# The fused score pass takes a negated minimum, and the row maxima are no longer negated in an operation of their own

## The diff under test

The fused pass multiplies the masked scores by -1 and reduces with the minimum, so that `masked` holds the negated scores and `row_min` the negated maximum. The exponential undoes the sign with its scale, takes `row_min` as its bias, and waits for `max_ok` itself. The negation, its wait and the semaphore `neg_max_ok` are gone. The diff leaves out the declarations.

```diff
@@ def exps(i, j, chunks=range(KC)):
-                    wait(act, neg_max_ok, i * G * KC + (j * KC + c + 1))
+                    wait(act, max_ok, i * G * KC + (j * KC + c + 1))
                     for h in range(c * R, (c + 1) * R):
                         last = act.activation(prob[:, j % 2, h, :], masked[:, j % 2, h, :], ACT.Exp,
-                                              bias=neg_max[:, j % 2, h:h + 1], accum_out=row_sum[:, j % 2, h:h + 1])
+                                              bias=row_min[:, j % 2, h:h + 1], scale=-1.0, accum_out=row_sum[:, j % 2, h:h + 1])
                     last.then_inc(exp_ok, 1)
@@ def maxima(i, j, chunks=range(KC)):
                         last = dve.tensor_tensor_reduce(masked[:, j % 2, h, :], ps[:, r, c * P:(c + 1) * P], mask[:, j, :],
-                                                        1.0, -3.0e38, ALU.add, ALU.max, row_max[:, j % 2, h:h + 1])
+                                                        -1.0, 3.0e38, ALU.add, ALU.min, row_min[:, j % 2, h:h + 1])
                     last.then_inc(max_ok, 1)
-                    wait(dve, max_ok, i * G * KC + (j * KC + c + 1))
-                    dve.tensor_scalar(neg_max[:, j % 2, c * R:(c + 1) * R], row_max[:, j % 2, c * R:(c + 1) * R], -1.0, None,
-                                      ALU.mult).then_inc(neg_max_ok, 1)
```

More of the change, by code:

```diff
@@ L136, in graph_layer @@
         masked = sb("masked", [P, 2, HEADS, S])
-        row_max = sb("row_max", [P, 2, HEADS])
-        neg_max = sb("neg_max", [P, 2, HEADS])
+        row_min = sb("row_min", [P, 2, HEADS])
         prob = sb("prob", [P, 2, HEADS, S])
@@ L178, in graph_layer @@
                              "oT_hi_ok"))
-        xT_lo_ok, v_a_ok, max_ok, neg_max_ok, inv_ok, x2T_lo_ok, h_lo_ok, pT_b_ok, oT_lo_ok, x2_ok, y_ok = (
-            sem(n) for n in ("xT_lo_ok", "v_a_ok", "max_ok", "neg_max_ok", "inv_ok", "x2T_lo_ok", "h_lo_ok",
+        xT_lo_ok, v_a_ok, max_ok, inv_ok, x2T_lo_ok, h_lo_ok, pT_b_ok, oT_lo_ok, x2_ok, y_ok = (
+            sem(n) for n in ("xT_lo_ok", "v_a_ok", "max_ok", "inv_ok", "x2T_lo_ok", "h_lo_ok",
                              "pT_b_ok", "oT_lo_ok", "x2_ok", "y_ok"))
```

## The computation

```python
nx = _layernorm(x, ln1_g, ln1_b)
q, k, v = (nx @ W + b).reshape(B, S, HEADS, HEAD_DIM)   # for Wq, Wk, Wv
scores = jnp.einsum('bqhd,bkhd->bhqk', q, k) / np.sqrt(HEAD_DIM)
scores = jnp.where(adj_mask[:, None, :, :], scores, NEG)
attn = jax.nn.softmax(scores, axis=-1)
x = x + (jnp.einsum('bhqk,bkhd->bqhd', attn, v).reshape(B, S, H) @ Wo + bo)
mlp = jax.nn.gelu(_layernorm(x, ln2_g, ln2_b) @ W1 + b1, approximate=False) @ W2 + b2
return x + mlp
```

## The kernel as it stood

| What | us |
|---|---|
| median of 3 runs | 799.44 |
| profiled execution, its own time | 801.03 |
| its span in the trace | 799.2 |
| TensorE busy | 751.8 (94%) |
| VectorE busy | 567.9 (71%) |
| ScalarE busy | 547.1 (68%) |
| GpSimd busy | 366.4 (46%) |
| the 512 fused passes, line 689, VectorE | 117.2, 285 ns each |
| the 128 negations, line 693, VectorE | 170 ns each (median) |
| the 512 exponentials, line 543, ScalarE | 198.9, 393 ns each |
| TensorE waiting for `oT_lo`, 84 to 735 us | 7.2 in 14 waits |
| TensorE waiting for `prob_n`, 84 to 735 us | 5.0 in 14 waits |
| TensorE waiting for `pT`, 84 to 735 us | 3.4 in 14 waits |
| ScalarE waiting for the negated maxima, whole span | 7.0 in 2 waits |

### Its profile

One profiled execution on the slowest core, in us unless ns is written; L12 is line 12 of the kernel. 1 busy time (PEld: TensorE's weight loads), 2 busy tenths in 40 slices (PEclk: granted clock), 3 DMA queues, 4 the chain that ended last, 5 costly groups with the idle time before them and its releaser, 6 DMA issues.

```text
span 799.2 us, 20304 instructions
## 1 busy us (share of the span) xinstructions
PE 751.8 (94%) x6380; PEld 663.0 (83%) x6380; DVE 567.9 (71%) x2407; ACT 547.1 (68%) x1628; POOL 366.4 (46%) x380
## 2 busy tenths in 40 slices
PE   3958999999999999999999999999999999999988
PEld 3847888888888888888888888888888888888878
DVE  5376778777776777777787777778777777876663
ACT  3534958768495876849587684958768594866853
POOL 3254454535445453544545354454535445453230
PEclk9868999999999999999999999999999999999989
DMA  6101001010100001010000101000010100000000
GB/s 196 36 1 31 9 21 30 20 36 13 43 7 20 29 20 36 13 43 7 23 26 20 36 13 43 7 25 25 20 36 13 43 7 27 22 20 9 14 14 27
DMA packets 31763, 21.49 MB, mean 27 GB/s; under 512 B 12800, under 2 KB 31488, under 8 KB 31744
## 3 DMA queue, kind: packets, MB, share of 16 engines
q1 hardware_dynamic: 28656, 21.11, 8.5%
q10 hardware_dynamic: 3088, 0.14, 0.3%
HBM read 12.86 MB, written 8.39 MB: 27 GB/s over the span
## 4 chain that ended last, share of the span: by engine, by line
PE 52%; issue 15%; POOL 11%; DVE 10%; ACT 10%; DMA 1%; ACTq 0%; DVEq 0%; POOLq 0%
PE ps L250 25%; PE ps L393 11%; ACT prob L543 7%; POOL x_hat L903 7%; PE ps L320 5%; POOL prob_n L922 4%; PE ps L330 3%; DVE st L633 3%; PE ps L257 3%; PE ps L303 1%; PE ps L412 1%; DMA g2c<-in_L_gnn_ln_g 1%; DVE oT_lo L708 1%; ACT oT_hi L554 1%; ACT x2T_hi L522 1%
## 5 line engine op out<-in xcount | busy, mean ns | idle before, releaser
L922 POOL TENSOR_TENSOR prob_n<-prob,inv_sum 128x512 f32<-128x512 f32 x128 | 131.9, 1042 | 243.9 <-DVE inv_sum L700 243.9
L543 ACT ACTIVATE prob<-masked,neg_max 128x128 f32<-128x128 f32 x512 | 198.9, 393 | 7.2 <-DVE neg_max L693 7.0
L393 PE MATMUL ps<-w_hi,h_hi 128*128 128x256 f32 x480 | 141.2, 294 | 0.0
L393 PE MATMUL ps<-w_lo,h_hi 128*128 128x256 f32 x480 | 135.6, 282 | 0.0
L393 PE MATMUL ps<-w_hi,h_lo 128*128 128x256 f32 x480 | 135.4, 282 | 0.0
L903 POOL TENSOR_SCALAR x_hat<-x_in,mv,rstd 128x256 f32<-128x256 f32 x62 | 89.1, 1448 | 80.4 <-DVE rstd L665 80.4
L689 DVE CUSTOM_DVE_ANT_0 masked<-ps,mask 128x128 f32<-128x128 f32 x512 | 117.2, 285 | 7.1 <-PE ps L303 7.1
L734 DVE TENSOR_TENSOR h_lo<-h_f,h_hi 128x512 fp32r<-128x512 f32 (+1 forms) x136 | 88.6, 660 | 35.9 <-ACT h_hi L566 30.7
L250 PE MATMUL ps<-x2T_hi,w_hi 128*128 128x512 f32 (+1 forms) x272 | 104.9, 388 | 1.7 <-ACT x2T_hi L522 0.7
L250 PE MATMUL ps<-x2T_hi,w_lo 128*128 128x512 f32 (+1 forms) x272 | 103.2, 381 | 0.0
L564 ACT ACTIVATE h_f<-ps,ff_bias 128x512 f32<-128x512 f32 (+1 forms) x136 | 96.0, 706 | 4.7 <-PE ps L250 4.5
(11 more groups left out here) (94 smaller groups left out, 1652.3 us busy)
## 6 DMA issues: line engine op xcount, KB each, us to landing
x_in<-in_x SPq DMA_DIRECT2D x16, 512.0 KB, 3.6
out<-y_out SPq DMA_DIRECT2D x64, 128.0 KB, 1.7
adj_in<-in_adj SPq DMA_DIRECT2D x16, 64.0 KB, 3.2
stage_b<-in_L_gnn_W SPq DMA_DIRECT2D x1, 1024.0 KB, 9.5
stage_c<-in_L_gnn_W SPq DMA_DIRECT2D x1, 1024.0 KB, 11.1
stage_a<-in_L_gnn_Wq SPq DMA_DIRECT2D x1, 256.0 KB, 5.3
stage_a<-in_L_gnn_Wk SPq DMA_DIRECT2D x1, 256.0 KB, 7.1
stage_a<-in_L_gnn_Wv SPq DMA_DIRECT2D x1, 256.0 KB, 7.4
```

What stands on the lines that cost most here:

```text
L393: last = pe.matmul(ps[:, WB, 0:H], *passes[n], start=(n == 0), stop=(n == 3 * FC - 1))
L543: last = act.activation(prob[:, j % 2, h, :], masked[:, j % 2, h, :], ACT.Exp, bias=neg_max[:, j % 2, h:h + 1], accum_out=row_sum[:, j % 2 ...
L922: nc.gpsimd.tensor_tensor(prob_n[:, j % 2, hs, :], prob[:, j % 2, hs, :], inv_sum[:, j % 2, hs].unsqueeze(2).broadcast_to([P, R, S]), ALU. ...
```

## Expected

The prediction took TensorE to bound the loop, with nothing gained in its 14 rounds and about 1 us in the first group: 799.4 - 1.0 = 798.4 us, between 796.4 and 800.9.

## Measured

The edit hardly moved the run time (-0.42%).

The changed kernel takes 795.27 us (median of 12 runs, 794.17 to 797.06), the kernel before 798.73 us (12 runs beside it, 796.84 to 800.53). The ratio is 0.9958 with a 95% interval of 0.9947 to 0.9970: faster by 0.42%, 3.4 us (2.4 to 4.2).

A forecast was written before the change was run, and what follows sets the result against it.

The forecast's parts named there:

- I expect nothing from the 14 loop rounds: Loop rounds: removing eight negations a round gains nothing, as TensorE bounds the loop and none of its waits is for negated maxima.
- The forecast for the negations in the loop: Loop: the first negation of a graph delays TensorE's weight load; the others end before other waits; 0 us gained.
- one of its readings: Second scores: TensorE's weight load waits 0.17 us for maxima; the gain is used up in a 0.26 us wait for `x2T_hi`.
- The other reading: Ahead of the `prob_n` wait: ScalarE's last row sum at 424.28, not the negation at 424.23, sets the inverse at 424.31 us.
- The first group: First group, no MLP to hide behind: negations of 0.43, 0.18 and a third of like size on the chain, about 1 us.
- The costs of the altered operations: Fused pass and exponential: cost what they cost before, since neither reads nor writes more elements.
- the rival: Fused pass 60 ns slower in each of 512 passes, about 804 us; slower by over 0.3% got 0.12.

## Afterwards

### Why the prediction was wrong

The change made the kernel 0.42% faster (3.4 us, interval 2.4 to 4.2), where about 1 us and a time within 0.3% of before were forecast. The sum also started from 799.44 us, the median of three runs; twelve gave 798.73, so 0.7 us of the distance to the forecast 798.4 is the base's.

**The main cause is not an operation but an address.** With the negations went a tile of 64 bytes per partition, so the hidden layer, the stationary operand of the down projection, began 64 bytes lower, no longer at a multiple of 128. Its 1,440 matmuls up to the last group then took 291, 279 and 279 ns instead of 294, 282 and 282. Moving the hidden layer by 64 bytes with every negation kept (and behind it only tiles that TensorE doesn't read) gave a ratio of 0.9953 and the same 279 ns; moving the tiles ahead of it instead gave 0.9983 (0.9961 to 1.0006) and 283 ns; moving it by 128 bytes gave 281 to 282 ns in one run; making the whole change with the old addresses kept gave 0.9982 and 282 ns.

**The step that failed: "I expect nothing from the 14 loop rounds", because only the operations of the diff were priced.** The rounds went from 651.35 to 649.84 us in all, and with the move alone, all negations kept, to 649.14. The sum had no term for tiles that move when a declaration goes, and so kept the time of instructions that the diff doesn't name.

**How 2.5 ns become 0.1 us.** From start to start the down projection's matmuls went from 119.5 to 117.0 ns. A round has 96 of them, so 0.24 us. Half of them come ahead of TensorE's wait for `prob_n` (the scaled probabilities), which ScalarE's exponentials set, and that wait took it up: it grew from 5.0 to 6.5 us in 14 rounds. The other half, 0.12 us, lies behind it, and the round shrank by 0.11 us. The transposed activations moved too and made the up projection slower, 11.31 us a round instead of 11.03; TensorE's wait for `pT` (the transposed probabilities), 0.25 us, disappeared and hid that. In 14 rounds this wait is 3.1 to 3.8 us in the four traces with the activations in their old place and at most 0.2 in the three with them moved.

**The forecast for the negations in the loop held, but one of its readings did not.** It held that TensorE's weight load waits 0.17 us for the maxima ahead of the second scores, that the change takes most of that away, and that the gain is used up 0.8 us later in a wait for ScalarE's copy `x2T_hi`. The 0.17 us stayed, although the maxima were then done 0.30 us before the load: in 14 rounds such gaps come to 7.9 us both before and after. There was no gain to use up, the wait for `x2T_hi` is 0.26 us as before, and here the forecast of nothing came out right by another way. The other reading, that ScalarE's row sums and not the negation release VectorE's inverse, was right: after the change VectorE stands idle 0.29 us ahead of it. With the old addresses, removing all negations moved 14 rounds by 0.36 us (651.35 to 650.99), with the new ones by 0.70 us the other way (649.14 to 649.84): nothing with a steady sign, from 1.5 us a round of freed VectorE.

**The first group was right in mechanism and size.** About 1 us was forecast from negations on its chain. The stretch from the third graph's first fused pass to the next group's transposes takes 17.77 us with the negations and 16.87 or 16.88 without, at either address: 0.9 us. Some 0.4 us of it went again right behind it, in a stretch of 3.90 us before and 4.30 after, at granted clocks of 0.76 and 0.61; the first two graphs gave 0.3 to 0.5 us back. From the first fused pass to the next group's value products, kernels with and without the negations take 43.60 and 42.61 us at the old addresses and 42.17 and 41.31 at the new: 1.0 and 0.9 us. Removing the negations with the addresses kept took 0.18% off the whole time, 1.4 us (0.2 to 2.6), in line with the 1 us.

**The costs of the altered operations were right.** The fused pass with -1 and the minimum took 285 ns as before, the exponential 394 against 393, so the rival, a pass slower by 60 ns with a time of about 804 us, did not come.

**What remains.** The rounds (1.5 us), the first group's negations (0.9) and the last group's 96 down-projection matmuls (119.9 ns from start to start before, 117.8 after, about 0.2 us) make 2.6 us of the 3.4. The rest is inside the interval and is not attributed. Nor do the two parts simply add up: the move alone gave a ratio of 0.9959, move and change together 0.9958. The start of the program may hold some of it. In the seven traces the 14 rounds begin at 70.3 to 71.5 us where the hidden layer lies 64 bytes off a multiple of 128 and at 72.8 to 74.2 where it does not, more than the negations' 0.9 us explains, and TensorE's clock differs there: in the small bias products of the first group alone, 5.20 us at a granted clock of 0.68 before stand against 3.59 at 1.00 after. With one trace of each kernel, chance and cause can't be told apart. The traces of before and after differ by 6.2 us in span, more than the medians, and 3.9 us of that lie ahead of the loop.

### What to carry to other kernels

Where a change adds or removes a tile, everything allocated behind it moves; look in the trace for lengths that changed on instructions that the diff doesn't touch, and repeat the change with an unused tile of the same size in the old place before the gain is credited to the operations. Here the operations were worth about 0.9 us in one unhidden group and nothing steady in 14 hidden rounds, and a 64-byte pad ahead of one stationary operand, without the change, gave as much as the change (a ratio of 0.9953 beside 0.9958). Removing 1.5 us a round from an engine that others don't wait for moved no round in a steady direction.

### What the runs showed of the hardware that was not expected

- In these runs a matmul's length depended on where its operand begins. As stationary operand (float32r, 128x128 blocks, 256 columns moved), a tensor 64 bytes past a multiple of 128 gave 279 ns, at a multiple 281 to 283 (116.2 to 117.2 and 118.8 to 119.6 ns from start to start). As moving operand (512 columns) it was the other way: 394 and 390 ns. Why is open, and so is any other offset. The Trainium skill (SBUF — State Buffer, section "Operand start alignment") states that an operand must start at a multiple of its element size; the hidden layer's 190,080 before and 190,016 after both are multiples of 4, so both are allowed, and the lengths still differ by 1%.
- TensorE ran its first q and k products at two paces. In the kernel before, matmuls of 512 columns start 0.43 us apart until 24.6 us and 0.23 us apart from 25.0 on; after the change the break comes at 22 us, and the first group's q and k products take 7.39 us instead of 8.39. The timeline of TensorE around the break, before and then after:

```profile
23.36 1.05 PE L250 MATMUL ps<-xT_lo,w_hi 128*128 128x512 f32 x2
24.22 0.63 PE L250 MATMUL ps<-xT_hi,w_hi 128*128 128x512 f32 x1
24.64 0.56 PE L250 MATMUL ps<-xT_hi,w_lo 128*128 128x512 f32 x1
25.04 0.39 PE L250 MATMUL ps<-xT_hi,w_hi 128*128 128x512 f32 x1
25.27 0.40 PE L250 MATMUL ps<-xT_hi,w_lo 128*128 128x512 f32 x1
```
```profile
21.44 0.63 PE L249 MATMUL ps<-xT_hi,w_lo 128*128 128x512 f32 x1
21.86 0.56 PE L249 MATMUL ps<-xT_hi,w_hi 128*128 128x512 f32 x1
22.26 0.40 PE L249 MATMUL ps<-xT_hi,w_lo 128*128 128x512 f32 x1
```

  The ratio, 1.9, is near that of TensorE's two clock levels, 1.2 and 2.4 GHz. In all seven traces the first record of the granted clock, 1.00, begins within 0.1 us of the break (24.98 us before, 22.21 after); ahead of it there is none, and the 1.00 that the profile prints for such a stretch is no record. The Trainium skill (TensorE: Matmul & The Clock Gate, section "Wait — 56ns, not 53.3ns?") gives 426.7 ns from start to start for 512 columns at the lower level and 215.7 at the higher; the 0.43 us here agrees with the first, and the 0.23 is a little over the second.
- The first matmul of the faster pace began at 22.26 to 22.43 us in the three traces with the hidden layer 64 bytes off, and at 22.95 to 25.04 in the four with it at a multiple of 128, long before anything reads it. With one trace of each kernel, chance and cause can't be told apart.
